# An attention layer over eight batches: TensorE's loop over the batches written out, three side jobs in other slots

### What does this kernel compute?

```python
h = concat([patches @ tok_w + tok_b, take(table, x_txt)])
n = layernorm(h)
q, k, v = split_heads(n @ Wqkv)
content = (q + u_bias) @ k.T
pos = relative_shift((q + v_bias) @ (pe @ Wpos).T)
h = h + (softmax((pos + content) * scale) @ v) @ Wproj + bproj
h = h + ffn(layernorm(h))     # Haar low band, fc1, gelu, fc2, inverse Haar
```

### What does the change do?

TensorE's loop over batches 1 to 5 becomes plain code, like batches 0, 6 and 7. The other engines keep their loops. The embedding's matmuls for batch b + 2 move from slots 34 and 35 to 18 and 19, its transposes from 36 and 37 to 21 and 22, and the value projection of batch b + 1 from 44 and 46 to 35 and 37. ScalarE and VectorE use the same constants: ScalarE adds the embedding's bias in the second embedding slot and copies the values out in theirs, VectorE copies the transposed embedding into `h` in slots 21 and 22.

```diff
-AT_EMB = (34, 35)
-AT_EMB_TURN = (36, 37)
+AT_EMB = (18, 19)
+AT_EMB_TURN = (21, 22)
 AT_FC2 = (38, 39, 40, 41, 42, 43)
-AT_V = (44, 46)
+AT_V = (35, 37)
 AT_NORM_TURN = (46, 47)
...
-            batch(0)
-            with pe.Fori(1, BATCH - 2) as b:
-                side["emptied"] = (emptied["norm_turn"], reached("norm_turn", b + 1, 1))
+            for b in range(BATCH):
                 batch(b)
-            side["emptied"] = (emptied["norm_turn"], reached("norm_turn", BATCH - 1, 1))
-            batch(BATCH - 2)
-            batch(BATCH - 1)
```

### What does the profiler show before the change?

How to read it: one execution, slowest core, us unless ns; L and a number is a source line. 1 busy time by engine, 2 the same in 40 slices (tenths; PEclk the granted TensorE clock), 3 DMA queues, 4 the chain that set the end, 5 groups by cost and what they waited for, 6 DMA issues and landing times.

```text
span 1005.2 us, 20964 instructions
## 1 busy us (share of the span) xinstructions
PE 872.7 (87%) x7026; PEld 555.6 (55%) x7026; DVE 717.0 (71%) x1395; ACT 692.1 (69%) x992; POOL 257.9 (26%) x207
## 2 busy tenths in 40 slices
PE   3659898989979999899979999799999998999854
PEld 2425555655646556565656566465666655565533
DVE  4237677877757877588757888488787876788651
ACT  2458677877758787587857877587877877776521
POOL 6434013422152212522143312512130210201012
PEclk9669899998979999799989999799998989999995
DMA  4599999998989979899889999899799988999300
GB/s 130 147 361 358 346 338 336 348 350 285 285 300 342 344 277 323 270 347 355 260 293 315 357 319 280 287 344 349 275 329 308 336 293 262 383 351 331 98 16 14
DMA packets 130437, 292.61 MB, mean 291 GB/s; under 512 B 15754, under 2 KB 35832, under 8 KB 130352
## 3 DMA queue, kind: packets, MB, share of 16 engines
q1 hardware_dynamic: 73776, 150.72, 46.4%
q10 hardware_dynamic: 49152, 130.70, 36.9%
q0 software_dynamic: 7424, 9.97, 3.6%
HBM read 139.12 MB, written 133.58 MB: 271 GB/s over the span
## 4 chain that ended last, share of the span: by engine, by line
PE 62%; DVE 12%; issue 8%; DMA 8%; ACT 8%; POOL 1%; SPq 1%; ACTq 0%; DVEq 0%; POOLq 0%
PE ps_turn L730 18%; PE ps_out L745 11%; PE ps_key L718 10%; PE ps_pos L706 9%; DVE s_shifted L1210 7%; DMA s_shifted<-scratch_raw 6%; ACT s_raw L941 2%; PE ps_side L682 2%; PE ps_side L635 2%; PE ps_side L692 2%; ACT s_probs_t L961 1%; PE ps_side L642 1%; DVE s_shifted L1214 1%; ACT s_hidden L932 1%; PE ps_side L653 1%
## 5 line engine op out<-in xcount | busy, mean ns | idle before, releaser
L1210 DVE CUSTOM_DVE_ANT_0 s_shifted<-ps_key,s_shifted 128x708 f32<-128x708 f32 (+1 forms) x384 | 342.8, 893 | 184.7 <-PE ps_key L718 168.3
L961 ACT ACTIVATE s_probs_t<-ps_turn 118x768 f32<-118x768 f32 (+1 forms) x384 | 292.3, 761 | 111.6 <-PE ps_turn L730 103.0
L941 ACT ACTIVATE s_raw<-ps_pos 128x708 f32<-128x708 f32 (+1 forms) x375 | 285.7, 762 | 97.2 <-PE ps_pos L706 89.4
L730 PE MATMUL ps_turn<-s_ident,s_shifted 128*118 128x128 f32 (+1 forms) x2304 | 310.3, 273 | 14.0 <-ACT s_probs_t L961 11.1
L730 PEld LDWEIGHTS ps_turn<-s_ident,s_shifted 128*118 128x118 f32 (+1 forms) x2304 | 265.6, 142 | 60.2 <-issue 23.4
L1214 DVE TENSOR_SCALAR s_shifted<-s_shifted,s_top 128x708 f32<-128x708 f32 (+1 forms) x384 | 258.9, 674 | 13.7
L706 PE MATMUL ps_pos<-s_pos_pack,s_q_pack 99*128 99x354 bf16 (+1 forms) x750 | 187.6, 333 | 38.4 <-issue 21.6
L718 PE MATMUL ps_key<-s_k_pack,s_q_pack 96*128 96x354 bf16 (+1 forms) x768 | 189.2, 329 | 22.2 <-DVE s_top L1210 21.5
L745 PE MATMUL ps_out<-s_probs_t,s_v_ones 118*32 118x256 f32 (+1 forms) x2304 | 177.4, 382 | 0.6 <-ACT s_probs_t L961 0.6
L706 PEld LDWEIGHTS ps_pos<-s_pos_pack,s_q_pack 99*128 99x128 bf16 (+1 forms) x750 | 61.1, 106 | 120.8 <-issue 80.8
L718 PEld LDWEIGHTS ps_key<-s_k_pack,s_q_pack 96*128 96x128 bf16 (+1 forms) x768 | 71.5, 103 | 89.0 <-DVE s_top L1210 45.1
(11 more groups left out here) (157 smaller groups left out, 671.1 us busy)
## 6 DMA issues: line engine op xcount, KB each, us to landing
scratch_raw<-s_raw ACTq DMA_DIRECT2D x160, 709.0 KB, 7.5
s_shifted<-scratch_raw SPq DMA_DIRECT2D x80, 1416.0 KB, 10.9
scratch_raw<-s_raw ACTq DMA_DIRECT2D x32, 443.1 KB, 6.4
s_shifted<-scratch_raw SPq DMA_DIRECT2D x16, 885.0 KB
s_k_pack<-s_parts SPq DMA_DIRECT2D x96, 88.5 KB, 7.1
s_patches<-patches POOLq DMA_DIRECT2D x8, 588.0 KB, 5.5
s_q_pack<-s_parts SPq DMA_DIRECT2D x96, 48.0 KB, 5.6
s_q_pack<-s_parts SPq DMA_DIRECT2D x96, 40.5 KB, 7.5
```

Source lines behind the costliest of these rows:

```text
L730: last = pe.transpose(tiles3(ps_turn, ROWS)[0:TP, j // 3, j % 3, 0:rows], shifted[n // GROUP % SHIFT_RING][0:rows, hh, j * TP:(j + 1) * TP ...
L941: act.activation(raw[w % RAW_RING][0:rows, hh, 1:SEQ + 1].rearrange("p (a n) -> p a n", a=2), bank[0:rows, :, 0:HALF], ACT.Copy).then_inc( ...
L961: act.activation(probs_t[m % 2][0:TP, hh, :, at:at + rows].rearrange("p (a b) n -> p a b n", a=2), tiles3(ps_turn, ROWS)[0:TP, :, :, 0:row ...
L1210: dve.tensor_tensor_reduce(out=both, in0=ps_key[0:rows, :, 0:HALF], in1=both, scale=1.0, scalar=-3.0e38, op0=ALU.add, op1=ALU.max, accum_o ...
```

### What were the times without the change?

| | before |
|---|---|
| median of 3 runs | 1005.93 us (1001.33 to 1007.42) |
| profiled execution | 1007.16 us, span 1005.2 us |
| TensorE matmul busy | 872.7 us (87%) |
| VectorE busy | 717.0 us (71%) |
| ScalarE busy | 692.1 us (69%) |
| GpSimd busy | 257.9 us (26%) |
| mean granted TensorE clock | 0.929 |
| chain of waits | TensorE 62%, VectorE 12%, issue 8%, DMA 8%, ScalarE 8% |

### Faster or slower?

New time over old: 1.0109, so slower.

| | before | after |
|---|---|---|
| median | 1004.06 us (4 runs, 1001.33 to 1007.42) | 1015.45 us (4 runs, 1011.14 to 1018.49) |
| ratio to before | | 1.0109, 95% interval 1.0056 to 1.0161 |
| profiled execution | 1007.16 us, span 1005.2 us | 1014.31 us, span 1012.4 us |
| TensorE matmul busy | 872.7 us | 878.5 us, the same 7026 instructions |
| mean granted TensorE clock | 0.929 | 0.924 |

A forecast was written before the change was run, and what follows sets the result against it. TensorE was taken to set the pace, with 62% of the chain of waits. 1006 - 21.6 - 3.5 - 3 = 978 us; 8 us back for a ScalarE jump of some 2 us made 986, range 974 to 1000.

The forecast's parts named there:

- half about the loop: TensorE's loop written out has no jump, so four gaps of about 5.4 us, 21.6 us together, go.
- half about the slots: Moved jobs change only TensorE's waits: 3.5 us won at slot 46, perhaps 3 us from the embedding.
- four idle gaps at the loop's jumps: TensorE idle before the position scores, waiting for nothing, where its program jumps back: 21.6 us together, expected to go.
- ScalarE's and VectorE's own jumps: Hidden behind TensorE's gap, at most 5.26 and 6.70 us; ScalarE's at 2 us returns 8 us, at 5 about 20.
- slow matmuls behind the gaps: TensorE's matmuls at the lower clock after each loop gap, 0.77 us a pair for 0.47; no gain counted.
- the moved slots keep TensorE's work and change only its waits: Claim for the moved embedding and value projection on TensorE: gains of 3.5 us and perhaps 3 us.
- about 3 us to be won: Embedding put into slots where TensorE already waits for VectorE: perhaps 3 of those 21.5 us come back.
- The copies on VectorE: Embedding's copies beside final means and variance cost TensorE 1.5 us more in six batches; with both jumps in full, 1007 us.
- the wait at slot 46: The normed turn waits there for the value projection to be copied out; moving it wins 3.5 us over six batches.
- The DMA engines: Above 90% busy in the middle batches, they could hold part of the gain; no size given.

### Why was the prediction wrong?

The prediction was 986 us, 974 to 1000; the kernel took 1015.45 us. Its half about the loop was right, its half about the slots had the wrong sign, and that is the larger one.

**The main cause.** The embedding had been free where it was. In slot 34 ScalarE runs the gelu with two table loads, 3.94 us in which TensorE gets no exponential; the embedding's matmuls filled that time. Moved to slots 18 and 19 they cost their own time, the slots they left hardly got shorter, and TensorE's clock fell to its lower level behind the idle time there. With the loop written out alone the kernel took 987.5 us; with the embedding moved too, 1014.5 us. In a mean batch of the two profiled executions, slots 16 to 23 got 3.7 us longer, 3.0 us of which is the embedding's own work, and slots 24 to 27 and 36 to 39 together 3.0 us longer, though no work of TensorE was put there. Much of this is the clock: TensorE's same 7026 matmuls were busy 857.3 us in the one execution and 875.5 us in the other (mean granted clock 0.951 and 0.927), 18.2 of the 32.9 us between the two spans. Putting unread matmuls of the embedding's size back into slots 34 and 35, 13 us of work, left the time of the changed kernel where it was (1013.74 us for 1015.45).

**The loop.** I said that the four idle gaps at the loop's jumps, 21.6 us, would go, and feared that ScalarE's and VectorE's own jumps, hidden behind them, would appear instead. The loop written out alone gave 18.6 us (ratio 0.9841, interval 0.9772 to 0.9911). The hidden jumps did not appear: at the four batch boundaries where ScalarE still jumps and TensorE doesn't, TensorE waited 0.73 or 0.74 us for it. Before the change it waited the same 0.73 us where both engines left their loops without a jump. The Trainium skill, "Advanced Engine Details and Errata", section "Control Flow Timing", gives a branch some 51 to 108 ns. For ScalarE the trace allows that; for TensorE it does not agree, the gap was 5.27 to 5.48 us, and the measurement decides. What fills the gap beside the branch itself no run shows. I had put the slow matmuls behind the gaps at nothing, and that held: TensorE's busy time fell from 872.7 to 857.3 us, but the first 16 slots of a batch got only 0.3 us shorter in the profiled executions (34.9 to 34.6).

**The embedding.** The step that failed is the sentence that the moved slots keep TensorE's work and change only its waits, with about 3 us to be won because the embedding goes into slots where TensorE already waits for VectorE. Instead of 3 us won, its move cost 27.0 us. Three things were missed.

- The waits were in other slots. Of the 21.5 us in the kernel before, slots 18 to 22 of the six batches with this job hold 0.9 us and slots 24 to 26 9.0 us. The key scores of slots 18, 19, 20, 24 and 25 in one batch:

```profile
445.96 0.47 PE L718 MATMUL ps_key<-s_k_pack,s_q_pack 96*128 96x354 bf16 x2
447.90 0.47 PE L718 MATMUL ps_key<-s_k_pack,s_q_pack 96*128 96x354 bf16 x2
450.16 0.49 PE L718 MATMUL ps_key<-s_k_pack,s_q_pack 96*68 96x354 bf16 x2 [0.16 <-DVE s_top L1210]
...
458.34 0.46 PE L718 MATMUL ps_key<-s_k_pack,s_q_pack 96*128 96x354 bf16 x2 [0.80 <-DVE s_top L1210]
...
459.92 0.48 PE L718 MATMUL ps_key<-s_k_pack,s_q_pack 96*128 96x354 bf16 x2 [0.45 <-DVE s_top L1210]
```

So there was nothing to fill. With the matmuls alone moved to slots 18 and 19, slots 16 to 23 took 2.1 us more in a batch for 2.2 us of work, and the slots behind the gelu, 36 to 39, 2.0 us more for none; the kernel lost 16.0 us in six batches.
- The room was somewhere else, where the embedding already stood, and the chain of waits named it: before, it went through ScalarE's table load, the gelu and the exponential behind it just where the embedding ran (start us, us, what):

```profile
483.24 1.28 ACT L932
...
484.53 1.39 ACT s_hidden L932
...
487.88 0.82 ACT s_probs_t L961
...
488.83 0.84 PE ps_turn L730 x6
```

- The clock. I left it out because it fell with and without a loop gap. In the changed kernel TensorE waited 0.89 and 1.43 us behind the gelu, and the stretch from there ran at a mean of 0.66 of the full clock, part of it at 1.2 GHz instead of 2.4; with unread matmuls in the wait it ran at 1.00, and slots 36 to 39 took 10.0 us instead of 13.2. The Trainium skill says in "TensorE: Matmul & The Clock Gate", section "What's actually happening", that "the default state is throttled, and activity releases the throttle"; the pair of runs with and without filler agrees.

**The copies on VectorE.** The prediction named them as a way to lose, at 1.5 us a batch beside the final variance. With the transposes and copies moved back alone the kernel took 1003.45 us for 1014.52, 11.1 us in six batches, 1.8 us each. That the sizes are close is in part luck: the 1.8 us also hold the transposes' own 0.76 us and a slower clock, which the prediction did not count. VectorE's timeline in the changed kernel shows them between the variance and the sum that TensorE waits for:

```profile
345.99 0.94 DVE L1152 TENSOR_REDUCE s_fin_total<-s_normed 118x6 f32<-118x768 f32 x1
346.97 0.17 DVE L1154 TENSOR_SCALAR s_fin_var<-s_fin_total 118x6 f32<-118x6 f32 x1
347.07 0.55 DVE L1078 COPY s_h<-ps_side 32x384 f32<-32x384 f32 x1
347.63 0.28 DVE L1080 COPY s_h<-ps_side 1x128 f32<-1x128 f32 x1
347.94 0.89 DVE L1205 CUSTOM_DVE_ANT_0 s_shifted<-ps_key,s_shifted 68x708 f32<-68x708 f32 x1
```

and TensorE behind them, twice waiting, then at the lower clock:

```profile
348.99 0.46 PE L718 MATMUL ps_key<-s_k_pack,s_q_pack 96*128 96x354 bf16 x2 [1.23 <-DVE s_top L1205]
...
351.39 0.77 PE L718 MATMUL ps_key<-s_k_pack,s_q_pack 96*128 96x354 bf16 x2 [1.28 <-DVE s_top L1205]
```

Part of this loss, too, is the clock: with unread matmuls in slots 23 and 24 beside those in 34 and 35, slots 24 to 27 took 8.5 us instead of 10.5, and the kernel 1003.5 us instead of 1013.74, with the copies still there. How large a part is not shown: slots 16 to 23 got 1.2 us longer by the added work, and the 8.5 us are below the 9.2 us of the kernel with the loop written out alone, so the added work won back more there than the copies had cost.

**The value projection.** I counted 3.5 us for the wait at slot 46. Moving it changed nothing that can be measured (1014.52 us with it in its old slots, 1015.45 us in the new). The last eight slots did get 1.6 us shorter in the profiled executions, but slots 36 to 39, where half of it now stands, got 1.0 us longer and slots 0 to 15 1.9 us. These 1.9 us are mostly waits for the DMA engines: in slots 0 to 12 of batches 1 to 4 VectorE waited 7.9 us for shifted tiles with the projection moved and 1.4 us with it in its old slots, 1.6 us a batch.

**The DMA engines.** They were named as something that could hold part of the gain. Of the loop's gain they took little: with the loop written out alone VectorE waited 13.5 us for shifted tiles instead of 9.8, though the DMA share of the chain of waits rose from 8% to 14%. The projection's gain they took back, as above. In the changed kernel VectorE waited 26.3 us in all, the longest once 4.45 us:

```profile
329.30 0.90 DVE L1205 CUSTOM_DVE_ANT_0 s_shifted<-ps_key,s_shifted 128x708 f32<-128x708 f32 x1 [4.45 <-DMA s_shifted<-scratch_raw]
```

Slowness alone is not what makes these waits grow: with the moved slots and the loop kept, the kernel took 1037.68 us and VectorE waited 5.5 us. Why they are long where the loop is written out and the projection moved was not tried.

### What carries over to other kernels?

Before you move work out of a slot, look at what the engine would do there without it: work that stands in another engine's long operation (here a gelu with two table loads) can be free, and moving it then buys little where it left and pays in full where it goes. An engine's sum of waits over a whole execution does not tell where there is room: count the waits of the very slots that the work is to go to. On TensorE a short wait can also cost through the clock behind it, so price an idle stretch by the granted clock that follows, not by its own length, and change one thing at a time: a loop written out that gave 1.6% was hidden here under a move that took more.

### What did the runs show of the hardware?

- A jump back to the start of TensorE's loop cost 5.27 to 5.48 us (5.82 to 6.25 us in the kernel with the moved slots alone), while behind ScalarE's and VectorE's jumps, with TensorE's loop written out, TensorE waited 0.87 us at most in the next slots. With the loop written out, the queue that carries instructions moved less, 57 packets and 0.93 MB instead of 65 and 1.06 MB: two packets fewer for each of the four jumps.
- More work made TensorE faster: 72 added matmul instructions in slots 34 and 35 cost no time, and 144 in four slots took 12 us off the changed kernel. The granted clock behind them was 1.00 in place of 0.66 and 0.62.
- A table load of ScalarE took 1.28 us and the next operation began right behind it. The Trainium skill, "ScalarE: Activation LUTs", section "What ACT_TABLE_LOAD costs", gives 1283 ns, which agrees, and a drain of about 1380 ns on top, of which this trace shows nothing.
